# Two graph-attention layers with residual norm: the last two blocks of layer 0 handed from VectorE to ScalarE and GpSimd

## The diff under test

For blocks 6 and 7, ScalarE multiplies the mean row with the mark of empty rows (the fill, into the space of `relu_pos`) and scales the aggregate in PSUM by the reciprocal (into the space of `raw`), 128 columns at a time. GpSimd adds both to the residual rows, 512 columns at a time. VectorE keeps the marks, the divisor, the reciprocal and the moments, in two functions at new places: the division at tiles 5 and 9, the moments at 10 and 15, the shift at 13 and 18 (before: division and moments together at 7 and 13, the shift at 10 and 16). The scores stay at 17 and 23. The other blocks are as before.

```diff
@@ -455,8 +457,27 @@
                 pool.wait_ge(relu_pos_made, f + 1)
                 G.tensor_tensor(relu_pos[f % 2], relu_pos[f % 2], flat(rows1[f % 2][:, :, :]), ALU.add).then_inc(resid_added, 1)
 
+            def fill_late(e):
+
+                pool.wait_ge(fill_made, e - BLOCKS + 3)
+                pool.wait_ge(resid_loaded[e % 2], 16 * (e // 2 + 1))
+                tiles = flat(rows[e % 2][:, :, :])
+                G.tensor_tensor(tiles, tiles, relu_pos[e % 2], ALU.add).then_inc(filled_made, 1)
+
+            def add_late(e):
+                pool.wait_ge(num_made, e + 1)
+                pool.wait_ge(filled_made, e + 1)
+                tiles = rows[e % 2][:, :, 1:D]
+                G.tensor_tensor(tiles, tiles, raw[e % 2].rearrange("p (s d) -> p s d", d=D)[:, :, 1:D], ALU.add).then_inc(late_added, 1)
+
             for e in range(0, BLOCKS, 2):
+                if e == BLOCKS - 2:
+                    fill_late(e)
+                    add_late(e)
+                    fill_late(e + 1)
                 make_rstd(e)
+                if e == BLOCKS - 2:
+                    add_late(e + 1)
                 make_rstd(e + 1)
                 sum_rows(e)
                 sum_rows(e + 1)
@@ -650,8 +671,23 @@
                 make_values1(b)
             store_r1(GROUPS - 2)
 
+            def scale_late(e):
+                act.wait_ge(empty_made, e + 1)
+                act.wait_ge(mean_ready, 1)
+                for s in range(K):
+                    ins = A.activation(relu_pos[e % 2][:, s * D:(s + 1) * D], mean_row[:, :], ACT.Copy, scale=empty[:, s:s + 1])
+                ins.then_inc(fill_made, 1)
+                act.wait_ge(recip_made, e + 1)
+                for s in range(K):
+                    ins = A.activation(raw[e % 2][:, s * D:(s + 1) * D], misc[e % 2][:, s * D:(s + 1) * D], ACT.Copy,
+                                       scale=recip[:, s:s + 1])
+                ins.then_inc(num_made, 1)
+
             keep_agg(6)
             keep_agg(7)
+            act.wait_ge(mask_made, 2 * CHUNKS)
+            scale_late(6)
+            scale_late(7)
             normalise(6)
             make_factors(6)
             make_values1(6)
@@ -848,6 +884,23 @@
                 dve.wait_ge(num_made, e + 1)
                 moments(e, tiles)
 
+            def divide_late(e):
+
+                got = misc[e % 2][:, :].rearrange("p (s d) -> p s d", d=D)
+                dve.wait_ge(agg_turned, e + 1)
+                if e > BLOCKS - 2:
+                    dve.wait_ge(fill_made, e - BLOCKS + 2)
+                V.tensor_scalar(empty[:, :], got[:, :, 0], 0.0, None, ALU.is_equal).then_inc(empty_made, 1)
+                dve.wait_ge(empty_made, e + 1)
+                V.tensor_tensor(den[:, :], got[:, :, 0], empty[:, :], ALU.add).then_inc(den_made, 1)
+                dve.wait_ge(den_made, e + 1)
+                dve.wait_ge(num_made, e)
+                V.reciprocal(recip[:, :], den[:, :]).then_inc(recip_made, 1)
+
+            def moments_late(e):
+                dve.wait_ge(late_added, e - BLOCKS + 3)
+                moments(e, rows[e % 2])
+
             def moments(e, tiles):
                 for s in range(K):
                     ins = V.bn_stats(stats[:, s, :], tiles[:, s, :])
@@ -940,7 +993,7 @@
                     keep_u1()
                 if jt == 27:
                     part_bound1()
-            for seg in range(1, GROUPS + 1):
+            for seg in range(1, GROUPS):
                 for jt in range(TILES):
                     make_weights(seg, jt)
                     if seg == 1 and jt == 3:
@@ -953,6 +1006,18 @@
                             shift_rows(e)
                         if jt == score_at:
                             score_rows(e)
+            for jt in range(TILES):
+                make_weights(GROUPS, jt)
+                for b, (divide_at, moments_at, shift_at, score_at) in enumerate(((5, 10, 13, 17), (9, 15, 18, 23))):
+                    e = BLOCKS - 2 + b
+                    if jt == divide_at:
+                        divide_late(e)
+                    if jt == moments_at:
+                        moments_late(e)
+                    if jt == shift_at:
+                        shift_rows(e)
+                    if jt == score_at:
+                        score_rows(e)
             for seg in range(GROUPS + 1, LAST + 1):
                 first = {GROUPS + 1: 7, GROUPS + 2: 9, GROUPS + 3: 12}[seg]
                 for jt in range(TILES):
```

More of the change, by code:

```diff
@@ L258, in gat_resnorm_pair_kernel @@
         ones1_made = sem("ones1_made")
+        fill_made = sem("fill_made")
+        late_added = sem("late_added")
         last_kept = sem("last_kept")
```

## The program it belongs to

```python
# layer 0
h = inlayer2 @ W.T + b
logits = (h @ w1 + b1)[:, None] + (h @ w2 + b2)[None, :]
coefs = softmax(leaky_relu(logits, 0.01) + NEG_BIG * (1 - (adj > 0)))
x = layernorm(x + coefs @ x)
# layer 1
h = x @ W1
e = leaky_relu((h @ a[:128])[:, None] + (h @ a[128:])[None, :], 0.2)
x = layernorm(x + elu(softmax(where(adj > 0, e, NEG_INF)) @ h))
```

## Where the time went without the edit

| | us |
|---|---|
| time, median of 3 runs (518.95 to 519.42) | 518.97 |
| the profiled execution's own time | 520.37 |
| its span | 518.5 |
| busy TensorE matmul | 497.0 (96%) |
| busy VectorE | 430.7 (83%) |
| busy ScalarE | 234.0 (45%) |
| busy GpSimd | 128.0 (25%) |

### Its profile

One profiled execution on the slowest core, in us unless ns is written; L12 is line 12 of the kernel. 1 busy time (PEld: TensorE's weight loads), 2 busy tenths in 40 slices (PEclk: granted clock), 3 DMA queues, 4 the chain that ended last, 5 costly groups with the idle time before them and its releaser, 6 DMA issues.

```text
span 518.5 us, 4957 instructions
## 1 busy us (share of the span) xinstructions
PE 497.0 (96%) x1437; PEld 241.8 (47%) x1437; DVE 430.7 (83%) x872; ACT 234.0 (45%) x416; POOL 128.0 (25%) x101
## 2 busy tenths in 40 slices
PE   6879999999999999999999989999999999999991
PEld 5434455545445544554444434444444444444441
DVE  4879797799868998688987999899988999699433
ACT  3777656667766677667771103023102111023132
POOL 0399990013201041011400143012201120022111
PEclk9989999999999999999999999999999999999997
DMA  8999799888989889898721000100020011001100
GB/s 309 384 386 376 256 293 318 286 280 274 338 268 298 271 298 324 270 300 283 235 87 41 21 1 20 41 1 27 15 81 1 0 41 40 1 1 40 40 20 21
DMA packets 44120, 85.42 MB, mean 165 GB/s; under 512 B 3065, under 2 KB 3646, under 8 KB 44094
## 3 DMA queue, kind: packets, MB, share of 16 engines
q1 hardware_dynamic: 39648, 76.75, 43.6%
q10 hardware_dynamic: 4446, 8.36, 4.6%
HBM read 80.87 MB, written 4.23 MB: 164 GB/s over the span
## 4 chain that ended last, share of the span: by engine, by line
PE 89%; DVE 5%; DMA 2%; issue 1%; ACT 1%; POOL 0%; ACTq 0%; POOLq 0%; DVEq 0%
PE acc L1104 79%; PE turned L1032 5%; DVE weights L813 3%; DMA adj_in<-in_adj_dram 2%; PE misc L1135 1%; PE acc L1022 1%; PE misc L1123 1%; DMA mask_t<-in_L_gnn_b_dram 1%; DVE rows L844 0%; ACT mask L502 0%; DVE agg L882 0%; DVE rows L836 0%; PE acc L1059 0%; PE acc L1049 0%; PE acc L1016 0%
## 5 line engine op out<-in xcount | busy, mean ns | idle before, releaser
L1104 PE MATMUL acc<-weights,values 128*128 128x512 f32 x736 | 332.3, 595 | 1.5 <-DVE weights L813 1.5
L813 DVE SCALAR_TENSOR_TENSOR weights<-r_rows,factor_t,mask_t 128x1024 f32<-128x1024 f32 x184 | 236.8, 1320 | 39.0 <-PE acc L1104 36.0
L1104 PEld LDWEIGHTS acc<-weights,values 128*128 128x128 f32 x736 | 134.3, 191 | 145.2 <-issue 135.8
L502 ACT ACTIVATE mask<-adj_in 128x1024 fp8e4<-128x1024 int32 x128 | 128.4, 1048 | 7.1 <-DMA adj_in<-in_adj_dram 7.1
L1104 PE MATMUL acc<-mask_t,values 128*128 128x512 f32 x272 | 119.0, 592 | 0.0
L813 DVE SCALAR_TENSOR_TENSOR mask_t<-r_rows,factor_t,mask_t 128x1024 f32<-128x1024 f32 x68 | 88.5, 1351 | 3.9 <-PE acc L1104 3.9
L441 POOL TENSOR_TENSOR rstd<-variance,half_neg 128x4 f32<-128x4 f32 x16 | 28.7, 1796 | 217.5 <-DVE variance L869 178.9
L1104 PEld LDWEIGHTS acc<-mask_t,values 128*128 128x128 f32 x272 | 51.4, 190 | 63.1 <-issue 59.3
L510 ACT ACTIVATE mask_t<-turned 128x512 f32<-128x512 f32 x64 | 38.1, 596 | 69.2 <-PE turned L1032 66.5
L1032 PEld LDWEIGHTS turned<-ident,mask 128*128 128x128 f32 x256 | 32.5, 143 | 37.3 <-issue 32.8
L576 ACT ACTIVATE adj_in<-adj_in,shift_n,rstd 128x128 f32<-128x128 f32 x28 | 11.5, 482 | 74.3 <-DVE shift_n L873 74.3
(11 more groups left out here) (148 smaller groups left out, 219.8 us busy)
## 6 DMA issues: line engine op xcount, KB each, us to landing
adj_in<-in_adj_dram SPq DMA_DIRECT2D x128, 512.0 KB, 4.3
mask_t<-in_L_gnn_inlayer_dram SPq DMA_DIRECT2D x8, 256.0 KB, 4.7
mask_t<-in_x_dram SPq DMA_DIRECT2D x4, 512.0 KB, 10.6
r_rows<-r_dram ACTq DMA_DIRECT2D x4, 512.0 KB, 4.5
rows<-in_x_dram ACTq DMA_DIRECT2D x8, 256.0 KB, 4.0
x_dram<-rows ACTq DMA_DIRECT2D x8, 256.0 KB, 3.3
adj_in<-x_dram SPq DMA_DIRECT2D x8, 256.0 KB, 2.6
out_dram<-adj_in ACTq DMA_DIRECT2D x7, 256.0 KB, 2.0
```

Source lines behind the costliest of these rows:

```text
L502: A.activation(mask[:, n % 2, h * 2 * BLOCK:(h + 1) * 2 * BLOCK], flat(adj_in[:, n % SLOTS, 2 * h:2 * h + 2, :]), ACT.Relu, scale=BIG, sat ...
L813: V.scalar_tensor_tensor(place_of(n), r_rows[:, seg % 2, :], factor_t[layer][:, jt:jt + 1], mask_bytes(g, q, k, 0, GROUP), ALU.max, ALU.mu ...
L1104: ins = mm(acc[seg % 2][b][:, :], values[:, jt, :], place_of(n)[:, b * BLOCK:(b + 1) * BLOCK], start=jt == 0, stop=jt == TILES - 1)
```

## Measured

The kernel now needs 0.62% less time.

The kernel with the change takes 515.95 us (median of 4 runs, 515.34 to 516.53); the kernel before 518.96 us (4 runs, 518.88 to 519.42). The ratio is 0.9938, 95% interval 0.9919 to 0.9958: 3.0 us, with 2.2 to 4.2 inside the interval. The profiled execution took 515.34 us, its span 513.5 us.

A forecast was written before the change was run, and what follows sets the result against it. TensorE was taken to bound the first segment of layer 1, back to back except two gaps waiting for VectorE's weights. Sum: 518.97 - 1.5 + 0.2 = 517.7 us, range 517.1 to 518.9.

The forecast's parts named there:

- the size of the gaps: First segment of layer 1: TensorE's two waits for VectorE's weights, 1.5 us together, are all the change can win.
- the forecast's own sum: Whole kernel: 518.97 us less 1.5 us of gaps plus 0.2 us left gives 517.7 us.
- The 0.2 us counted as left: First weight tile after block 6's scores: of a 0.52 us gap, 0.2 us stays; slack between nothing and 1 us.
- The contention: Layer 1, blocks 6 and 7: each GpSimd 128x512 add costs VectorE about 0.9 us, 3.6 us for four.
- room for the other engines: Each block's new chain, about 1.3 + 2 + 2 us, has some five weight tiles, nearly 9 us, before the moments.
- the forecast's account of VectorE's load: First segment of layer 1: about 4.5 us leaves VectorE, contention returns 3.6 us, net saving about 0.9 us.

## Review

### Why the prediction was wrong in its size

**The main cause.** In the first segment of layer 1 TensorE stood three times because VectorE was late with a weight tile: shortly at tile 8 and longer at tiles 14 and 18 (of 32, counted from 0). With the change it never stands there: from tile 5 of that segment to a fixed place early in the next it takes 54.67 us, in two traces of the change, against 56.94 us in the kernel before and 56.95 us in the kernel before with two unused semaphores. These 2.27 us, 0.44% of the time, are what the change is shown to gain. The direction was forecast rightly (517.7 us, faster), and so was the kind of loss, TensorE waiting for VectorE's weights. The size was not: the forecast gain was 1.3 us, the measured 3.0, and the time, 515.95 us, is below the range of 517.1 to 518.9.

**The step that failed: the size of the gaps.** The forecast took the idle time that the profile lists before two products, 0.95 and 0.52 us, as the whole loss, "all that the change can win". Counted from start to start the loss is 2.27 us. With the change the products keep a steady pace: from tile 5 (283.91 us) to the instruction behind tile 27 (323.39 us) they take 1.717 us a tile. In the kernel before, the first products of tiles 8, 14 and 18 and the instruction behind tile 27 started here (timeline before):

```profile
291.89 0.67 PE L1104 MATMUL acc<-weights,values 128*128 128x512 f32 x1
303.39 0.70 PE L1104 MATMUL acc<-weights,values 128*128 128x512 f32 x1 [0.95 <-DVE weights L813]
311.04 0.70 PE L1104 MATMUL acc<-weights,values 128*128 128x512 f32 x1 [0.52 <-DVE weights L813]
328.31 0.38 PE L1143 MATMUL misc<-adj_in,x_sum 128*128 128x128 f32 x2
```

At the steady pace from tile 5 (286.55 us) they were due at 291.70, 302.00, 308.87 and 326.04 us. They are late by 0.2, 1.39, 2.17 and 2.27 us: the whole difference of the stretch, in three stalls.

The list of waits shows less for two reasons, both to be read from the records. A product's record lasts 0.592 us, but in a steady run the next one starts 0.429 us after it; idle time is counted from the end of the record, so 0.16 us of each stall is not in it. And the first product behind a stall has a record of 0.67 to 0.70 us, and the next follows it after 0.50 to 0.53 us, another 0.1 us. That is 0.27 us for each of the two gaps. The stall at tile 8 is 0.27 us in all and is not listed. So 1.47 + 0.80 = 2.27 us. The durations of these 92 products in ns, as min/median/max, before and after:

```profile
L1104 PE MATMUL acc<-weights,values x92: 592/592/697, 286.5 to 327.9; 128*128 128x512 f32 x92
L1169 PE MATMUL acc<-weights,values x92: 592/592/595, 283.9 to 323.0; 128*128 128x512 f32 x92
```

Tile 8 is the first weight tile behind VectorE's work for block 6. VectorE began it at 290.46 us and had it ready at 291.75; TensorE, which loads weights one product ahead, would have loaded from it at 291.27. The profile names no releaser for this load, so that VectorE was the cause is read from these times, and from the stall being gone in every kernel in which that work is lighter or elsewhere.

With 2.27 us in place of the 1.5 and nothing left over, the forecast's own sum gives 516.7 us.

**The 0.2 us counted as left.** The forecast gave the second gap, at tile 18, between nothing and 1 us of slack and booked 0.2 us of loss. The slack there was 0.8 us (weights ready at 305.39 us, product at 306.2) and the loss none. This part of the estimate held, on its good side.

**The contention.** The forecast charged 0.9 us of VectorE's time for each 128x512 addition on GpSimd, 3.6 us for four. The charge is real and smaller. (Blocks 6 and 7 are the two that the change moves; each has two additions.) Three weight tiles beside most of the two additions of block 6 took 5.17 us, and three tiles in the kernel before, beside none, 3.68: 1.5 us for two. Three tiles beside the second addition of block 7 took 4.68 us, 1.0 more. The mean and variance of block 6 (its moments), made beside the first addition of block 7, took 1.73 us from first to last instruction, those of block 7, beside none, 1.63. That makes about 2.6 us in all, 0.65 us for each, and it fell where VectorE had tiles in hand, as forecast: TensorE did not wait. "Perfetto Trace Analysis" of the Trainium skill, section Optimizing Scalar/DVE Operations, warns that moving work between GpSimd and VectorE might not help because they share an SBUF read port. Here the additions did slow VectorE, and still 4.5 us went off it for about 2.6 us of delay: a net 1.9 us, where the forecast had 0.9. What made the delay, no run shows.

**The places, which the forecast did not price.** It spoke of the work that leaves VectorE and read the new tiles only as room for the other engines. They matter nearly as much. With VectorE keeping everything and only the places changed, the kernel took 516.87 us (ratio 0.9965, 0.9947 to 0.9982) and the stretch 55.02 us, 1.92 us of the 2.27. With VectorE's fill and addition left out and the old places kept, the stretch was 54.67 us and the time 517.58 us (ratio 0.9964, 0.9951 to 0.9978). So either does all or nearly all of it, and the two are not added up. That the sign came out right is therefore no test of the forecast's account of VectorE's load: the places alone would have brought it, and in this the forecast had luck.

VectorE's own idle time shows where the places help. It writes the weights into a ring of four buffers, and before the work for block 6 began it waited for TensorE to free one, at tiles 6 and 7 (timeline before):

```profile
282.88 1.28 DVE L813 SCALAR_TENSOR_TENSOR weights<-r_rows,factor_t,mask_t 128x1024 f32<-128x1024 f32 x1 [0.87 <-PE acc L1104]
284.60 1.28 DVE L813 SCALAR_TENSOR_TENSOR weights<-r_rows,factor_t,mask_t 128x1024 f32<-128x1024 f32 x1 [0.43 <-PE acc L1104]
...
290.46 3.68 DVE L813 SCALAR_TENSOR_TENSOR weights<-r_rows,factor_t,mask_t 128x1024 f32<-128x1024 f32 x3
```

It then made no weights for 4.7 us (285.80 to 290.46), with everything of block 6 in one lump, and gained back only 1.717 - 1.227 = 0.49 us per tile (TensorE's pace less VectorE's, 3.68 / 3) before block 7 and the scores came. With only the places changed, the division and addition of block 6 came two tiles earlier, and VectorE went from tile 6 to tile 9 without a wait:

```profile
282.05 5.06 DVE L813 SCALAR_TENSOR_TENSOR weights<-r_rows,factor_t,mask_t 128x1024 f32<-128x1024 f32 x4
```

The 1.3 us of waiting are so used up; the other 0.6 of the 1.92 us are not assigned. The new places move the work (block 6 by two tiles, block 7 by four) and split it in two, and no run tells these apart; nor does one hand the work over at the old places.

**The remaining 0.7 us, and the range.** Of the measured 3.0 us, 0.7 lie outside the stretch, and no run ties them to the change. Tile 5 of this segment is reached at 283.91 to 286.55 us in six traces whose products up to there are the same, and from the first turning of the aggregate (91.23 to 93.87 us) to tile 5 all six take 192.7 us: what differs, differs in the first 94 us, in code that is the same (the last section shows the clock's part in it). The traced execution before was a long one, with a span of 518.5 us where 18 timed runs have 515.8 to 518.1. The timed runs' own spans say the same: their median is 516.8 us for these 18 runs and 514.4 us for the nine of the change, 2.4 us less, of which the stretch is 2.27. Both intervals of the change (0.9919 to 0.9958, and 0.9925 to 0.9973 when it was run again, at 516.21 us) hold the 0.9956 that 2.27 us alone would give. Timed runs of the change lie between 515.34 and 517.57 us, those of the kernel before between 517.63 and 520.02. So nothing on record needs a second effect of the change; one of a few tenths is not excluded. A range with its low end at 517.1 us had no room for that scatter, nor for stalls half as long again as their idle time.

### What to carry to other kernels

Measure a wait of TensorE from start to start against the steady pace of its products, not by the idle time listed before it: here the list left out 0.27 us at each of two gaps and a third stall altogether. When one engine feeds another through a short ring, look where the feeder waits for a free place before its side work begins, and put that work there; here moving and splitting it brought 1.92 us where leaving it out brought 2.27, and the two gains did not add. Once the ring never ran dry, further relief of the feeder brought nothing.

### What the runs showed of the hardware

In two of the six traces the clock fell behind a short wait of TensorE near the start. In the trace of the kernel before it stood idle for 2.42 us until a mask was ready, at 32.09 us, and then the granted clock fell to half, the 1.2 GHz level (windows; us, busy and count, granted clock, DMA share, GB/s):

```profile
30.00:32.00 2.00, 0.00 (x0) 1.00 1.05 386
32.00:34.00 2.00, 1.91 (x7) 0.76 1.06 390
34.00:36.00 2.00, 2.00 (x4) 0.50 1.04 383
36.00:38.00 2.00, 2.00 (x7) 0.88 1.05 380
```

In the trace of the change the same wait was 1.39 us and the clock stayed at its full level:

```profile
30.00:32.00 2.00, 0.85 (x5) 1.00 1.05 386
32.00:34.00 2.00, 2.00 (x6) 1.00 1.05 386
34.00:36.00 2.00, 2.00 (x9) 1.00 1.06 388
```

At the lower level products took 1061 ns that otherwise take 592 (min/median/max of the five between 32 and 36 us, before):

```profile
L1104 PE MATMUL acc<-weights,values x5: 595/1061/1061, 32.6 to 35.5; 128*128 128x512 f32 x5
```

The transpose of the mask began 0.94 us later (32.09 against 31.15 us), and by the first turning of the aggregate the trace of before was 2.64 us behind (93.87 against 91.23 us). The other 1.7 us are the clock's: the rows give 2 x (0.24 + 0.50 + 0.12) = 1.72 us of full speed lost. What came late was a DMA. ScalarE made this mask as soon as its input had landed, and DMA is busy without a break in these rows, so a small shift in a landing decides:

```profile
30.98 1.06 ACT L502 ACTIVATE mask<-adj_in 128x1024 fp8e4<-128x1024 int32 x1 [0.31 <-DMA adj_in<-in_adj_dram]
```

In the trace of the kernel with two unused semaphores the clock fell to 0.50 at another place, between 22 and 24 us, after a wait of 2.0 us for the first weights, and not here.

A row that prints 1.00 this early is no proof of the full level; the duration of the products is. In the kernel with VectorE's work left out the first products with weights took 1061 ns up to 24 us, although its rows from 20 to 24 us print 1.00, and the change did the same when it was run again:

```profile
L1090 PE MATMUL acc<-weights,values x4: 1061/1061/1190, 20.5 to 23.2; 128*128 128x512 f32 x4
```

The start's scatter follows these durations. Tile 5 of the first segment of layer 1 is reached at 283.91 us in the two traces in which such products took 592 ns from 21 us on and kept to it, at 284.78 to 284.99 us in the three in which some of them took 1061 ns until 23 or 24 us, and at 286.55 us in the one with the fall behind the mask.
